# Scan layer: the inner projection made two chunks ahead, its preparation spread over the steps, and four of 32 products du*B made by ScalarE and TensorE

### What is the reference?

```python
proj = x @ W_in.T
hs, gate = jnp.split(proj, 2, axis=-1)
hs = silu(causal_depthwise_conv(hs, conv_w) + conv_b)          # 4 taps
ssm_in = hs @ W_x.T
dt_r, Bm, Cm = jnp.split(ssm_in, [R, R + N], axis=-1)
dt = jax.nn.softplus(dt_r @ W_dt.T + b_dt)
A = -jnp.exp(A_log)
def step(state, inp):
    dt_t, B_t, C_t, u_t = inp
    dA = jnp.exp(dt_t[:, :, None] * A)
    state = dA * state + dt_t[:, :, None] * B_t[:, None, :] * u_t[:, :, None]
    y = jnp.einsum('bin,bn->bi', state, C_t)
    return (state, y)
y = ys + hs * Dp
y = y * jax.nn.silu(gate)
out = y @ W_out.T
```

### What was edited?

`MOVED` is new: in four steps of a chunk (7, 11, 17, 28) du*B is made another way. TensorE transposes du so that tokens lie in the partitions, ScalarE copies that to SBUF (`du_t`), multiplies each block of 128 tokens by B as a scalar per partition (`du_b`; B by tokens comes from a further transpose, `b_t`), and TensorE transposes the product back into the bank of PSUM that the scan reads. `POOLED` shrinks from 10 steps to 8, and the steps whose product VectorE makes from 22 to 20. The inner projection (`HS`) is made two chunks ahead and no longer one, with four groups more ahead of the first chunk; all pieces have new places in the order of the steps, mostly one to a step. The matrix that spreads a row is now one column read with a stride of zero in place of a full tile, and half of `yg` lives in `sp_e`.

```diff
-    HS0, CONV0, YT2, XP, OUT0, OUT1, DT0, YT0, GATE0, G = 0, 4, 8, 10, 11, 12, 13, 17, 19, 23
-    BANK = [0, 1, 0, 1, 0, 1, 0, 1, 0, 1, 0, 1, 1, 1, 0, 1, 0, 1, 0, 1, 0, 1, 0]
-    OLD, OWN = (YT2, YT2 + 1, OUT0, OUT1), (YT0, YT0 + 1)
-    FIRST = G - len(OLD) - len(OWN)
-
-    PIECES = {g: at for g, at in ([(HS0 + i, (i, 1)) for i in range(4)] + [(CONV0 + i, (4 + 2 * i, 2)) for i in range(4)]
-                                  + [(YT2, (12, 1)), (YT2 + 1, (13, 1)), (XP, (14, 2)), (OUT0, (16, 2)), (OUT1, (18, 1))]
-                                  + [(DT0 + i, (19 + i, 1)) for i in range(4)] + [(YT0, (22, 1)), (YT0 + 1, (23, 1))]
-                                  + [(GATE0 + i, (25 + i, 1)) for i in range(TB)])}
-    PROLOGUE = [g for g in PIECES if g not in OLD and g not in OWN]
+    HS, CONV, DU, YT = (19, 20, 25, 26), (2, 3, 5, 7), ((0, 1), (8, 9)), (17, 18, 4, 6)
+    XP, OUT0, OUT1, DT0, GATE0, BT, G = 10, 11, 12, 13, 21, 27, 28
+    BANK = [1, 0, 1, 0, 1, 0, 1, 0, 1, 0, 1, 0, 0, 0, 1, 0, 1, 0, 1, 0, 1, 0, 1, 0, 1, 0, 1, 0]
+    OLD, OWN = YT[2:] + (OUT0, OUT1), DU[0] + DU[1] + YT[:2]
+
+    PIECES = {g: at for g, at in ((DU[0][0], (0, 1)), (DU[0][1], (0, 1)), (CONV[0], (1, 2)), (CONV[1], (3, 2)), (YT[2], (5, 1)),
+                                  (CONV[2], (5, 2)), (YT[3], (6, 1)), (CONV[3], (7, 2)), (DU[1][0], (9, 1)), (DU[1][1], (10, 1)),
+                                  (XP, (11, 2)), (OUT0, (13, 2)), (OUT1, (15, 2)), (DT0, (17, 1)), (DT0 + 1, (18, 1)),
+                                  (DT0 + 2, (19, 1)), (DT0 + 3, (20, 1)), (YT[0], (21, 1)), (YT[1], (22, 1)), (HS[0], (23, 1)),
+                                  (HS[1], (24, 1)), (GATE0, (25, 1)), (GATE0 + 1, (26, 1)), (GATE0 + 2, (27, 1)),
+                                  (GATE0 + 3, (28, 1)), (HS[2], (29, 1)), (HS[3], (30, 1)), (BT, (30, 1)))}
+    PROLOGUE = list(HS + CONV + (XP, DT0, DT0 + 1, DT0 + 2, DT0 + 3, GATE0, GATE0 + 1, GATE0 + 2, GATE0 + 3, BT))
+    FIRST = len(PROLOGUE) + len(HS)
     CRING, BRING = 4, 2
-    POOLED = (2, 5, 9, 12, 16, 18, 21, 23, 25, 28)
-    OWNED = STEPS - len(POOLED)
+    POOLED = (2, 5, 10, 14, 16, 19, 23, 26)
+    MOVED = (7, 11, 17, 28)
+    SCALE_AT = {7: 4, 11: 8, 17: 14, 28: 25}
+    OWNED = STEPS - len(POOLED) - len(MOVED)
+    FILLED = OWNED + 2 * len(MOVED)
     SLOTS = 4
-    USES = [(k, role) for k in range(STEPS) for role in ((0, 1) if k in POOLED else ("spread", 0, 1))]
+    USES = [(k, role) for k in range(STEPS) for role in ((0, 1) if k in POOLED or k in MOVED else ("spread", 0, 1))]
     BU_AHEAD = 3
...
-    SPLIT_AT = (18, 19)
-    SILU_AT, SILU_GATE_AT, LN_AT, READ_AT = 12, 5, 24, 3
-    DT_STEPS = (25, 28, 29, 30, 31)
+    SPLIT_AT = (15, 16)
+    SILU_AT, SILU_GATE_AT, TAIL_AT, LN_AT, READ_AT = 9, 1, 14, 22, 3
+    DT_STEPS = (24, 28, 29, 30, 31)
...
+            def du_by_tokens(c, p, q, i):
+
+                pe.wait_ge(s_du, c * IB + (2 + 2 * q))
+                for tb in (2 * i, 2 * i + 1):
+                    for j in range(2):
+                        at = (tb % 2) * 2 * P + j * P
+                        mm = nc.tensor.transpose(p_w[:, BANK[DU[q][i]], at:at + P], du[:, p, 2 * q + j, tb * P:(tb + 1) * P], ident_sb[:, :])
+                mm.then_inc(s_wk, 1)
+
+            def b_by_tokens(c):
+
+                R = BCR + RK
+                pe.wait_ge(s_wkf, count(c, XP) + 1)
+                for tb in range(TB):
+                    mm = nc.tensor.transpose(p_w[:, BANK[BT], tb * R:(tb + 1) * R], rest[:, tb * P:(tb + 1) * P], ident_sb[0:R, 0:R])
+                mm.then_inc(s_wk, 1)
+
...
+            def bu_from_tokens(c, p, k, j):
+
+                if k not in MOVED:
+                    return
+                pe.wait_ge(s_a, c * len(MOVED) + (MOVED.index(k) + 3))
+                wait_slot(pe, c, k, j)
+                for tb in range(TB):
+                    mm = nc.tensor.transpose(p_q[:, slot(p, k, j), tb * P:(tb + 1) * P], du_b[:, tb, j * P:(j + 1) * P], ident_sb[:, :])
+                mm.then_inc(s_bb, 1)
+
             def spread(c, p, k):
-                if k in POOLED:
+                if k in POOLED or k in MOVED:
                     return
                 n = k % NS
                 if k == 0:
                     pe.wait_ge(s_parts, c + 1)
                 wait_slot(pe, c, k, "spread")
-                nc.tensor.matmul(p_q[:, slot(p, k, "spread"), :], pick_sb[:, n, :], parts[:, p, :], start=True, stop=True).then_inc(s_bb, 1)
+                nc.tensor.matmul(p_q[:, slot(p, k, "spread"), :], pick_sb[:, n:n + 1].broadcast_to([P, P]), parts[:, p, :], start=True, stop=True).then_inc(s_bb, 1)
 
...
+            for i, g in enumerate(HS):
+                pe.wait_ge(s_wkf, len(PROLOGUE) + max(i - 1, 0))
+                for o, a, b, start, stop in products(None, 1, 0, g):
+                    mm = nc.tensor.matmul(o, a, b, start=start, stop=stop)
+                mm.then_inc(s_wk, 1)
             for k in range(SPREAD_AHEAD):
                 spread(0, 0, k)
 
@@ -1087,26 +1137,32 @@
                 for k in range(STEPS):
                     if k + SPREAD_AHEAD < STEPS:
                         spread(c, p, k + SPREAD_AHEAD)
+                        bu_from_tokens(c, p, k + SPREAD_AHEAD, 0)
                     elif not last:
                         spread(c + 1, 1 - p, k + SPREAD_AHEAD - STEPS)
                     if k >= Y_LAG:
                         add_y(c, p, k - Y_LAG)
                     elif not first:
                         add_y(c + -1, 1 - p, STEPS + k - Y_LAG)
+                    if k + SPREAD_AHEAD < STEPS:
+                        bu_from_tokens(c, p, k + SPREAD_AHEAD, 1)
                     if k in SPLIT_AT and not last:
                         subtract(c, SPLIT_AT.index(k))
                     for at, g, i, n in issue_order(first, last):
                         if at == k:
-                            piece(c, 1 - p, nhalf, g, i, n, first, last)
+                            if g in HS:
+                                piece(c, p, half + 1, g, i, n, first, last)
+                            else:
+                                piece(c, 1 - p, nhalf, g, i, n, first, last)
 
...
+            def empty_du(c, q, i):
+
+                act.wait_ge(s_a, c * len(MOVED) + (2 + q * sum(k < NS for k in MOVED)))
+                act.wait_ge(s_wk, count(c, DU[q][i]) + 1)
+                nc.scalar.copy(du_t[:, 2 * i:2 * i + 2, :], p_w[:, BANK[DU[q][i]], :].rearrange("p (t n) -> p t n", t=2)).then_inc(s_wkf, 1)
+
+            def scale_du(c, p, k):
+
+                i, n = MOVED.index(k), k % NS
+                act.wait_ge(s_wkf, count(c, DU[k // NS][1]) + 1)
+                if i == 0:
+                    at_least(act, s_bb, filled(c + -1, MOVED[-1]) + 2)
+                else:
+                    act.wait_ge(s_bb, filled(c, MOVED[i - 1]) + 2)
+                for tb in range(TB):
+                    op = nc.scalar.activation(du_b[:, tb, :], du_t[:, tb, :], ACT.Copy, scale=b_t[:, p, tb, n:n + 1])
+                op.then_inc(s_a, 1)
 
...
                     dve.wait_ge(s_du, c * IB + (2 if k == 0 else 4))
-                if k in POOLED:
+                if k in POOLED or k in MOVED:
                     return
                 q = k // NS
-                dve.wait_ge(s_bb, owned(c, k) + 1)
+                dve.wait_ge(s_bb, filled(c, k) + 1)
                 for j in range(2):
                     wait_slot(dve, c, k, j)
                     nc.vector.tensor_tensor(p_q[:, slot(p, k, j), :], du[:, p, 2 * q + j, :], p_q[:, slot(p, k, "spread"), :],
...
-                i = owned(0, k)
+                i = in_sbuf(k)
                 for j in range(2):
-                    dve.wait_ge(s_bu, c * (2 * OWNED) + (i * 2 + j + 1))
-                    dve.wait_ge(s_da, c * (2 * OWNED) + (i * 2 + j + 1))
+                    if k in MOVED:
+                        dve.wait_ge(s_bb, filled(c, k) + (j + 1))
+                    else:
+                        dve.wait_ge(s_bu, c * (2 * OWNED) + (owned(0, k) * 2 + j + 1))
+                    dve.wait_ge(s_da, c * (2 * in_sbuf(STEPS)) + (i * 2 + j + 1))
                     nc.vector.tensor_tensor_scan(h[:, k % 4, j, :], da[:, k % 4, j, :], p_q[:, slot(p, k, j), :], carry[:, p, k, j:j + 1],
                                                  ALU.mult, ALU.add).then_inc(s_scan, 1)
```

More of the change, by code:

```diff
@@ L790, in owned, with filled, in_sbuf @@
     def owned(c, k):
-        return c * OWNED + (k - sum(i < k for i in POOLED))
+        return c * OWNED + (k - sum(i < k for i in POOLED) - sum(i < k for i in MOVED))
+    def filled(c, k):
+        return c * FILLED + (k - sum(i < k for i in POOLED) + sum(i < k for i in MOVED))
+    def in_sbuf(k):
+        return k - sum(i < k for i in POOLED)
     def slot(p, k, role):
@@ L811, in count @@
         if c is None:
-            return sum(i < g for i in PROLOGUE)
+            return PROLOGUE.index(g)
         if isinstance(c, int) and c == 0:
@@ L838, in mamba @@
```

(103 more changed lines are left out.)

6 lines of the change are left out of this document (3 added, 3 removed).

### Where does the old version spend its time?

How to read it: one execution, slowest core, us unless ns; L and a number is a source line. 1 busy time by engine, 2 the same in 40 slices (tenths; PEclk the granted TensorE clock), 3 DMA queues, 4 the chain that set the end, 5 groups by cost and what they waited for, 6 DMA issues and landing times. The chain is left out here.

```text
span 9234.2 us, 145703 instructions
## 1 busy us (share of the span) xinstructions
PE 7899.7 (86%) x39122; PEld 5361.1 (58%) x39122; DVE 7443.9 (81%) x8586; ACT 5603.4 (61%) x9566; POOL 6859.5 (74%) x3316
## 2 busy tenths in 40 slices
PE   9999999987888888888888888888888888888789
PEld 2775577654555555555555555555555555555578
DVE  7004400218999999999999999999999999999986
ACT  1222122337777777777777777777777777777763
POOL 0000000008999999999999999999999999999972
PEclk9999999998999999999999999999999999999989
DMA  0000000443444444444444444444444444444352
GB/s 26 14 14 28 5 14 20 120 127 113 123 128 125 127 127 125 127 126 125 128 127 128 125 125 128 128 127 125 126 127 128 127 125 125 127 129 125 121 173 81
DMA packets 610624, 985.61 MB, mean 107 GB/s; under 512 B 60275, under 2 KB 245591, under 8 KB 600519
## 3 DMA queue, kind: packets, MB, share of 16 engines
q1 hardware_dynamic: 600647, 909.34, 30.9%
q0 software_dynamic: 9216, 67.11, 4.0%
HBM read 812.65 MB, written 96.47 MB: 98 GB/s over the span
## 5 line engine op out<-in xcount | busy, mean ns | idle before, releaser
L1377 POOL TENSOR_TENSOR mm_hc<-mm_h,mm_c 128x1024 f32<-128x1024 f32 x2048 | 4810.5, 2387 | 89.1 <-DVE mm_h L1325 79.4
L1325 DVE TENSOR_TENSOR_SCAN mm_h<-mm_da,mm_carry,mm_p_q 128x512 f32<-128x512 f32 x2816 | 3443.1, 1264 | 0.0
L1073 PEld LDWEIGHTS mm_p_y<-mm_ident,mm_hc 128*128 128x128 f32 x16384 | 2044.3, 148 | 463.7 <-issue 320.7
L1073 PE MATMUL mm_p_y<-mm_ident,mm_hc 128*128 128x128 f32 x16384 | 2272.2, 285 | 4.8 <-POOL mm_hc L1377 4.7
L1205 ACT ACTIVATE mm_da<-mm_dt,mm_a 128x512 f32<-128x512 f32 x2816 | 1871.0, 716 | 196.9 <-DMA mm_dt<-mm_sp_e 178.9
L1306 DVE TENSOR_TENSOR mm_p_q<-mm_du,mm_p_q 128x512 f32<-128x512 f32 x2816 | 1787.7, 681 | 107.9 <-POOL mm_du L1361 66.2
L1318 DVE TENSOR_TENSOR_SCAN mm_h<-mm_p_q,mm_carry,mm_bu 128x512 f32<-128x512 f32 x1280 | 1561.8, 1262 | 33.8 <-POOL mm_bu L1368 30.0
L1368 POOL TENSOR_TENSOR mm_bu<-mm_du,mm_b 128x1024 f32<-128x1024 f32 x640 | 1517.5, 2371 | 33.5 <-DMA mm_b<-bc 32.0
L1054 PE MATMUL mm_p_q<-mm_parts,mm_pick 128*128 128x512 bf16 x1408 | 572.1, 406 | 822.0 <-DVE mm_h L1325 611.5
L1193 ACT ACTIVATE mm_p_q<-mm_dt,mm_a 128x512 f32<-128x512 f32 x1280 | 864.1, 686 | 389.8 <-DVE mm_h L1325 233.6
L1043 PE MATMUL mm_p_w<-mm_hs,mm_taps 128*128 128x512 f32 x2048 | 962.8, 592 | 0.0
(11 more groups left out here) (236 smaller groups left out, 9279.7 us busy)
## 6 DMA issues: line engine op xcount, KB each, us to landing
mm_c<-bc SPq DMA_DIRECT2D x2048, 256.0 KB, 3.3
mm_b<-bc SPq DMA_DIRECT2D x640, 256.0 KB, 3.5
mm_dt<-mm_sp_e POOLq DMA_DIRECT2D x64, 1024.0 KB, 7.7
xn<-fc_xn SPq DMA_DIRECT2D x256, 128.0 KB, 2.1
mm_xn<-xn SPq DMA_DIRECT2D x64, 512.0 KB, 4.9
mix<-mm_out SPq DMA_DIRECT2D x128, 256.0 KB, 3.7
co_xo<-mix SPq DMA_DIRECT2D x128, 256.0 KB, 2.8
at_xT<-in_xT SPq DMA_DIRECT2D x4, 2048.0 KB, 10.4
```

The lines of the kernel that those rows point to most:

```text
L1073: mm = nc.tensor.matmul(y_block(tb, j), hc[:, k % HB, j, tb * P:(tb + 1) * P], ident_sb[:, :], is_transpose=True, start=False, stop=(k % N ...
L1325: nc.vector.tensor_tensor_scan(h[:, k % 4, j, :], da[:, k % 4, j, :], p_q[:, slot(p, k, j), :], carry[:, p, k, j:j + 1], ALU.mult, ALU.add ...
L1377: nc.gpsimd.tensor_tensor(hc[:, k % HB, :, :], h[:, k % 4, :, :], c_sb[:, k % CRING:k % CRING + 1, :].broadcast_to([P, 2, T]), ALU.mult).t ...
```

### What were the times without the change?

| | before |
|---|---|
| time, median of 3 runs | 9237.67 us (9236.28 to 9253.34) |
| the profiled execution's own time | 9236.31 us |
| its span in the trace | 9234.2 us |
| busy share of the span: PE / DVE / ACT / POOL | 86% / 81% / 61% / 74% |
| mean granted TensorE clock | 0.949 of full speed |

### What happened to the run time?

Change in run time: -1.1%.

The changed kernel takes 9139.5 us (median; 9123.8 to 9144.5) against 9238.6 us before, a ratio of 0.9891 with a 95% interval of 0.9879 to 0.9903: 1.1% or about 99 us faster, inside the predicted range and about 31 us short of the forecast. The profiled execution took 9138.68 us.

What follows compares the result with a forecast made beforehand. The prediction took VectorE to bound the scan layer, with GpSimd close behind. From 9237 us it subtracted 151 us of removed products and added 22 us of waits: 9108 us, range 9065 to 9190.

Steps and rivals of the forecast that it cites:

- The main cause, the work taken off VectorE: Scan layer: VectorE makes products for 20 steps, not 22, 2.36 us less per chunk, 151 us over 64 chunks.
- Both limits had to move: Scan layer: GpSimd makes 8 products, not 10, about 4.7 us less per chunk; both limits fall, VectorE stays nearer.
- What was given back: Scans waiting for new products made through engines working in order: 20 to 25 us taken back, 22 in the sum.
- The later first scan: Ahead of the scans: the inner projection for the first chunks costs a few us once.
- Where the waits came from: Moved steps: products pass GpSimd's du, TensorE, ScalarE and TensorE again, so some scans wait for them; 20 to 25 us.
- The load added to TensorE and ScalarE: Per chunk: TensorE about 7 us more on some 87, ScalarE 9 to 10 us more on 76.
- The other side, TensorE falling behind for 3 us per chunk: Steps with transposes: TensorE, 92% busy, delivers spreads and products late, adding 192 us, giving 9278 us; slower had chance 0.12.

### Why was the prediction right?

**The main cause, the work taken off VectorE: right.** The forecast was that VectorE sets the length of a chunk and that two pairs of products less, 2.36 us per chunk, would be worth 151 us. VectorE's work fell from 104.00 to 101.42 us per chunk, 2.58 us or 165 us over 64 chunks; the products explain 2.36 us of it, and the small rest lies in the scans, which follow one another a little more closely, and was not followed further. That the moved products are the cause, and not the new arrangement, is shown from both sides. In the old arrangement, with four of VectorE's products and two of GpSimd's cut to one column in every chunk and nothing added elsewhere, the kernel took 9142.3 us, 96 us less than the 9238.6 before. With the new arrangement and VectorE's and GpSimd's old shares it took 9287.0 us, 148 us more than the changed kernel's 9139.5 and 48 us more than before. That last run had GpSimd's products at their old steps, which the new places don't suit, so its 48 us are not a clean price of the arrangement.

**Both limits had to move: right, and more tightly than it was put.** The forecast said that GpSimd's limit goes down together with VectorE's, and that VectorE's instructions follow one another without gaps. There were gaps: before the change VectorE was idle for 1.20 us of a chunk, and about 0.5 us of that were waits for GpSimd's products. With only VectorE's four products cut to one column the old kernel took 9197.1 us (41 us less), since GpSimd's 103.20 us of work then filled a chunk of 104.50. With only two of GpSimd's products cut it took 9223.7 us (15 us less). The 96 us with both cuts are thus more than the sum of the two. Without the two products taken off GpSimd, more than half of VectorE's saving would be expected to become waiting, as it did in the first of these runs (1.78 us less work, a chunk 0.69 us shorter).

**What was given back: right in kind, too small.** The forecast took back 20 to 25 us for waits of the scans on the new path through engines that work in order. Measured were 56 us: VectorE's idle time rose from 1.20 to 2.07 us per chunk. The later first scan, forecast as "a few us once" and not put into the sum, is 9.3 us, and 1 us was added at the end. 9238.6 - 165 + 56 + 10 = about 9140 us, as measured. The forecast of 9108 us lacked 34 us of waits and 10 us at the two ends and counted 14 us too little of VectorE's saving. That these errors go against each other, and the miss is only 31 us, is luck.

**Where the waits came from: not as forecast.** The scans of the moved steps hardly ever wait for their product. What is late is other work of TensorE that stands behind the transposes: the spread row of step 18 (0.84 us per chunk) and the sum over the states at step 3 (0.68 us on average). The second has its cause in an order on ScalarE: it copied the transposed du out of PSUM behind decays that wait for VectorE, both banks stayed full, TensorE stood still for 2.95 us and then ran at a granted clock of 0.50. With that order alone turned round the kernel took 9089.9 us (0.9848 of the kernel before as timed with it, against 0.9891), and the waits for the sum over the states fell from 40.7 to 4.4 us. Removing the wait at step 18, by moving the third moved step to 21, left the time where it was within the measurement (a ratio of 0.9886 against 0.9891): waits at other steps, for GpSimd's du and ScalarE's decays, took most of its place.

**The load added to TensorE and ScalarE: right for the new instructions, too high for the engines.** Forecast were about 7 us more per chunk on TensorE, which would make it 92% busy, and 9 to 10 on ScalarE. By groups of instructions the new transposes take 8.1 us of a chunk (0.15 us each for those of the products, 95.8 us / 632) and the two spreads fewer give back 1.0 us; ScalarE's new copies and scalings take 9.2 us. But TensorE's busy time rose by 3.2 us, to 87% of a chunk, and ScalarE's by 7.7 us: neighbouring instructions of an engine overlap, and the sum of the groups counts that time twice.

**The other side, TensorE falling behind for 3 us per chunk: not seen as a whole.** The mechanism is there, late spread rows and sums, at about 1.5 us per chunk. But half of it depends on an order and not on the load: with the same work on TensorE (90.2 us per chunk) the turned order on ScalarE gave 45 us of VectorE's idle time back.

### What carries over to other kernels?

Where two engines are both almost full, read the work of each per round, and not only what waits for what: taking 1.8 us off the fuller one gave 0.7 us, and only work taken off both gave most of it (1.5 us for 1.9). When work goes to engines that have room on average, look for the places where they have none, a burst between two short steps or a bank that is emptied behind an unrelated wait, and give back a good part of the gain for them in the forecast. A wait that is removed is worth its length only if nothing stands close behind it.

### What did the runs show of the hardware?

- A short stop of TensorE can cost twice: after stops of 2.27 and 2.95 us close together the granted clock was 0.50 (1.2 GHz) in the window that followed, and eight transposes took 1.91 us and not 1.04, four convolution matmuls 3.78 and not 1.88. It doesn't always: of 20 chunks with a stop of 2.95 us at this place, after one of 1.9 to 2.3 us, the four matmuls took 2.5 to 3.8 us in 19, and 1.99 us at a granted clock of 1.00 in one.
- At a turn of the loop over chunks (up to 5115.6 us) TensorE stood still for 3.74 us with nothing to wait for that the profile shows ("issue"), and VectorE idled 1.17 us on average at the first step of these chunks (1.33 us before the change). The Trainium skill's page "Runtime: NRT & Kernel Launch", section "Instruction fetch mechanics", says that a taken branch whose target isn't in the current window of instructions stalls until it is fetched. The trace is in line with that; no run here changed the loop.
- A product of a single column on VectorE still took 0.155 us against 0.681 us for 512 columns, so a cut to one column takes away less than the whole.
